# Reordering the seam between routing and the first expert slots in a two-MLP, one-attention kernel

## Chip, core and metric

One NeuronCore of a Trainium2 chip. The metric is the device time of the whole kernel in microseconds. The engines are TensorE (PE; its weight loads are PEld), VectorE (DVE), ScalarE (ACT), GpSimd (POOL) and SyncE (SP, which issues DMAs).

## What is computed

A layer in three parts on x of shape (2, 2048, 256): half of an MLP block, causal attention with one head of 128, and the same MLP block again with the same weights.

```python
x = x + 0.5 * ffn(layernorm(x))
x = x + attention(layernorm(x))
x = x + 0.5 * ffn(layernorm(x))

def ffn(x):                                   # routed MLP, 3 experts, one winner a token
    xln = ln(x, ln1); x = x + sigmoid(xln @ Wr) * (xln @ Wv) @ Wo; state = xln @ Ws
    h = ln(x, ln2)
    conf = sigmoid(h @ conf_w)                # one for each expert
    bids = conf * capital_shares * sigmoid(h @ w_diff) + h @ W_aff
    winner = argmax(bids)
    # expert 0 and 1: square(relu(h @ K_e)) @ V_e; expert 2: (h @ W1 * sigmoid(state @ W2)) @ W3
    return x + expert[winner](h, state) * conf[winner] / (conf[winner] + 1e-6)
```

## The kernel before

Products that need full precision are made from two halves: a tile is split into `hi` (ScalarE rounds) and `lo` (VectorE subtracts), and `passes` runs three matmuls, hi*hi, hi*lo, lo*hi.

An MLP has two phases. **Phase a** goes over 8 groups (`NG`) of 512 tokens: layer norm, gate, second layer norm, and then the routing of each group, spread over the queues by hand. For group g the routing is: `z2` (ScalarE, second norm into `out_rows`), `residual` and `rowz` (the other columns of `out_rows`, on VectorE and GpSimd), `T2` (TensorE turns the rows), `h_hi` and `h_lo` (the split), `bids` (matmul), `bd` (ScalarE copies), `bidT` (turned back), `bid_sum`, `conf` (sigmoid), `gates` (winner, counts), `prefix` (matmul with a triangle), `win`, `rank` (row number, semaphore `posr`) and `scatter` (GpSimd, four indirect DMAs of 128 rows each into `routed_rows`). `stats2` and `rs2` give the second norm's mean and scale.

**Phase b** goes over 18 slots (`NSLOT`) of 256 rows of one expert. The first 8 (`EARLY_SLOTS`) need only the first 5 groups; their table is made in phase a. The tables of the rest (`late_tiles`, `late_places`, `late_starts`, `late_regions`, `late_alone`, `late_numbers`) are made on VectorE during slots 4 to 6, and the last one sets the semaphore `flag`. Slot j is: `z_in` and `row_in` (SyncE loads), `sT(j,0)` and `sT(j,1)` (TensorE turns the rows), `shi` and `slo` (the split), `K(j,0)` and `K(j,1)` (first product, 24 matmuls each, two quarters each), and for each of four quarters `relu` (ScalarE), `square` (ScalarE) or the gate (`sigm` on ScalarE, `gated` on VectorE and ScalarE), `sq` (VectorE, the same square in full) and `hrlo` (GpSimd, the difference); then `V(j)` (second product, 48 matmuls), `orow` (VectorE) and `send` (GpSimd, indirect DMA to the result). `k_in(j)` (GpSimd, 2 x 256 KB) loads the expert's half of the first weights. The quarters are made in the order 2, 3, 1, 0 (`QUARTERS`).

All engines run in order, each with a list of steps written out in the functions below; semaphores tie them. At the start of phase b groups 5, 6 and 7 are still being routed: group 7's last steps stand in slots 3 and 4. SyncE loads slot 8 only when `flag` is set, all groups are scattered, and the pad rows (`pads`, GpSimd, slot 6) are written. Buffers share addresses: `b.x` of group 7 is `x_rows2`, and slot 1's `hr` tile lies over `x_rows2` and `x_rows3`, so writing there waits for `residual(7)` (semaphore `res`) and `rowz(7)` (semaphore `rowz`). `T2` of groups 6 and 7 uses PSUM banks 7 and 5 for the first column and bank 0 for the second; bank 0 is also where `V` writes.

The times below use these names with the group or slot in brackets: `bids(6)`, `V(0)`, `square(1,0)` is slot 1, first quarter made, `h_lo(6,1)` is the second column of group 6, `sT(2,1)` part 1 of slot 2.

## Time and profile before

| | us |
|---|---|
| median of 3 runs | 1070.33 |
| runs | 1067.18 to 1073.81 |
| profiled execution | 1073.81 |
| its span | 1072.1 |
| busy in it: PE / DVE / ACT / POOL | 925.1 / 738.3 / 587.5 / 545.9 |
| mean granted TensorE clock | 0.93 of full speed |

The span runs from the first to the last instruction. A row of the timeline has the start, the length, the engine, the line, what it writes and reads, and in brackets how long the engine was idle before it and what ended that. Lines 431 and 766 are helpers; the tile names tell which step a row belongs to (`v,hr` is V, `slot_zT,k` and `slot_zT,kx` are K). The first MLP takes 0 to about 435 us of the span, attention to about 670, the second MLP the rest.

### The profile page before, as it was taken

What the parts mean: (1) busy time and instruction counts of PE and PEld (TensorE: products, weight loads), DVE (VectorE), ACT (ScalarE), POOL (GpSimd) and SP (SyncE); (2) the same over time, 40 slices, a digit from 0 to 9 for tenths busy, and PEclk for the clock granted to TensorE, in tenths of its full rate; (3) what the DMA queues carried; (4) which work ended last, traced back from release to release, by engine and by line L of the source; (5) the groups of instructions that cost most, each with busy time, mean ns of one, the idle gap of its engine ahead of it and who ended that gap; (6) DMA issues with size and microseconds to landing.
All of it is one profiled execution on the core that took longest, in us unless ns stands there. A gap on an engine that the chain in (4) does not pass through costs nothing.

```text
span 1072.1 us, 20295 instructions
## 1 busy us (share of the span) xinstructions
PE 925.1 (86%) x6490; PEld 853.0 (80%) x6490; DVE 738.3 (69%) x1871; ACT 587.5 (55%) x1279; POOL 545.9 (51%) x656
## 2 busy tenths in 40 slices
PE   7998767979799997788998898888878889799997
PEld 6786657879799887777887787766667779799997
DVE  4679986668766665366776567689976778766663
ACT  3767746463555553256653555586646545455552
POOL 3445766575666666471122001157656476566664
PEclk8978988988899999899999999999979889899998
DMA  7323256354655443220111122204264355555542
GB/s 253 119 86 151 82 196 203 107 180 176 195 168 150 146 141 103 82 64 11 60 60 40 40 79 86 72 21 172 112 193 149 103 195 194 156 159 157 156 137 66
DMA packets 72975, 134.58 MB, mean 126 GB/s; under 512 B 7422, under 2 KB 54398, under 8 KB 72704
## 3 DMA queue, kind: packets, MB, share of 16 engines
q0 software_dynamic: 19232, 73.75, 20.6%
q1 hardware_dynamic: 53632, 59.42, 17.8%
q8 instruction: 62, 1.02, 0.4%
q14 instruction: 49, 0.40, 0.1%
HBM read 89.81 MB, written 44.64 MB: 125 GB/s over the span
## 4 chain that ended last, share of the span: by engine, by line
PE 19%; DVE 19%; issue 8%; POOL 5%; ACT 5%; DMA 2%; POOLq 2%; SPq 0%; DVEq 0%; ACTq 0%
PE bank L431 10%; PE banks4to L1995 3%; PE banks4to L431 2%; DVE state_gate L1467 2%; PE bank L2007 2%; DVE pT_lo L2285 1%; ACT p L2155 1%; POOL out_x L1672 1%; POOLq L1704 1%; DVE chunk_max L2275 1%; POOL attn_x L2383 1%; POOL hr_lo L1665 1%; DVE relu_squared L1469 1%; DMA kx_lo<-first_product_halves 1%; ACT pT_hi L2164 1%
## 5 line engine op out<-in xcount | busy, mean ns | idle before, releaser
L1665 POOL TENSOR_TENSOR hr_lo<-relu_squared,hr_hi 128x512 fp32r<-128x512 f32 (+1 forms) x144 | 178.7, 1254 | 110.5 <-ACT hr_hi L1043 61.3
L431 PE MATMUL bank<-v_hi,hr_hi 128*128 x544 | 161.2, 296 | 22.5 <-POOL hr_lo L1665 19.3
L431 PE MATMUL bank<-v_hi,hr_lo 128*128 x544 | 157.6, 290 | 0.0
L431 PE MATMUL bank<-v_lo,hr_hi 128*128 x544 | 157.3, 289 | 0.0
L1455 DVE TENSOR_TENSOR relu_squared<-relu 128x512 f32<-128x512 f32 (+1 forms) x108 | 100.4, 933 | 56.7 <-ACT relu L1017 35.3
L431 PEld LDWEIGHTS bank<-v_hi,hr_hi 128*128 128x128 f32 x544 | 108.1, 199 | 27.1 <-issue 27.0
L1043 ACT CAST hr_hi<-relu_squared 128x512 fp32r<-128x512 f32 (+1 forms) x36 | 21.4, 596 | 191.9 <-DVE relu_squared L1469 191.9
L431 PEld LDWEIGHTS bank<-v_hi,hr_lo 128*128 128x128 f32 x544 | 108.0, 199 | 0.1
L431 PEld LDWEIGHTS bank<-v_lo,hr_hi 128*128 128x128 f32 x544 | 107.6, 198 | 0.0
L1446 DVE TENSOR_TENSOR slot_zT_lo<-banks4to,slot_zT_hi 128x512 fp32r<-128x512 f32 (+1 forms) x68 | 42.0, 655 | 85.8 <-ACT slot_zT_hi L999 79.3
L1599 POOL DMA_INDIRECT routed_rows<-out_rows,row_index x64 | 65.5, 1023 | 48.0 <-DVE row_index L1199 32.7
L1017 ACT ACTIVATE relu<-bank,slot_k_bias,slot_relu 128x256 f32<-128x256 f32 (+1 forms) x144 | 71.2, 544 | 29.1 <-PE bank L431 22.0
L431 PE MATMUL bank<-slot_zT_hi,kx_hi 128*128 128x256 f32 (+1 forms) x288 | 84.4, 293 | 1.5 <-DMA kx_lo<-first_product_halves 1.5
L1561 POOL TENSOR_SCALAR rsqrt_work<-mean_var 128x4 f32<-128x4 f32 x16 | 5.5, 342 | 154.0 <-DVE mean_var L1114 153.8
L431 PE MATMUL bank<-slot_zT_hi,kx_lo 128*128 128x256 f32 (+1 forms) x288 | 83.2, 289 | 0.0
L431 PE MATMUL bank<-slot_zT_lo,kx_hi 128*128 128x256 f32 (+1 forms) x288 | 83.0, 288 | 0.0
L2155 ACT ACTIVATE p<-banks4to,minus_row_max 128x512 f32<-128x512 f32 (+2 forms) x80 | 49.7, 627 | 35.8 <-DVE minus_row_max L2278 27.7
L1030 ACT ACTIVATE hr_hi<-relu 128x512 fp32r<-128x512 f32 (+1 forms) x108 | 66.1, 612 | 4.1 <-issue 1.8
L2164 ACT CAST pT_hi<-bank 128x512 fp32r<-128x512 f32 (+1 forms) x72 | 39.2, 564 | 41.3 <-PE bank L2007 40.7
L431 PE MATMUL bank<-zT_hi,w_hi 128*128 128x512 f32 x96 | 44.4, 462 | 19.0 <-DVE r_gate L1336 15.8
L2285 DVE TENSOR_TENSOR pT_lo<-bank,pT_hi 128x512 fp32r<-128x512 f32 (+1 forms) x72 | 47.0, 658 | 19.5 <-ACT pT_hi L2164 19.0
L431 PEld LDWEIGHTS bank<-slot_zT_hi,kx_hi 128*128 128x128 f32 x288 | 56.7, 197 | 2.3 <-DMA kx_lo<-first_product_halves 2.3
(334 smaller groups left out, 3158.3 us busy)
## 6 DMA issues: line engine op xcount, KB each, us to landing
kx_hi<-first_product_halves POOLq DMA_DIRECT2D x36, 512.0 KB
kx_lo<-first_product_halves POOLq DMA_DIRECT2D x36, 512.0 KB
slot_z<-routed_rows SPq DMA_DIRECT2D x60, 256.0 KB
slot_row<-routed_rows SPq DMA_DIRECT2D x30, 258.0 KB
attn_x<-x_after_ffn SPq DMA_DIRECT2D x16, 256.0 KB, 2.8
attn_out<-x_after_ffn SPq DMA_DIRECT2D x16, 256.0 KB, 2.7
x_after_attention<-attn_out SPq DMA_DIRECT2D x16, 256.0 KB, 2.1
x_rows<-x_after_attention SPq DMA_DIRECT2D x8, 512.0 KB, 4.4
```

Of the source, the lines that this page charges most:

```text
L431: mm = pe.matmul(outv, w(pw), m(pm), start=(n_first and k == 0), stop=(n_last and k == 2))
L1017: last = act.activation(b.r[n % 2][:, h, 0:m], raw, ACT.Relu, bias=b.kb[:, j, at:at + 1], scale=b.fl[:, j:j + 1])
L1030: act.activation(b.hr[j % 2][0][:, 2 * q:2 * q + 2, 0:m], b.r[n % 2][:, :, 0:m], ACT.Square).then_inc(f["hrhi"], 1)
L1446: dve.tensor_tensor(b.sh[j % 2][1][:, part, :, 0:n], slot_bank(b, j, part).rearrange("p (c n) -> p c n", c=CC)[:, :, 0:n], b.sh[j % 2][0][ ...
L1455: dve.tensor_tensor(b.sq[n % 2][:, :, 0:width(j)], one, one, ALU.mult).then_inc(f["sq"], 1)
L1467: r.link(dve.scalar_tensor_tensor(gate, one, b.fl[:, j:j + 1], gate, ALU.mult, ALU.max))
L1599: pool.indirect_dma_start(routed, bass.IndirectOffsetOnAxis(b.posi[g % 2][:, t:t + 1].bitcast(U32), 0), b.rows[g % 2][:, t, :], None).then ...
L1665: pool.tensor_tensor(b.hr[j % 2][1][:, 2 * q:2 * q + 2, 0:m], b.sq[n % 2][:, :, 0:m], b.hr[j % 2][0][:, 2 * q:2 * q + 2, 0:m].bitcast(F32) ...
L1995: mm = pe.matmul(out[:, at:at + n], b.kq[pw][:, q, 0, t * P:(t + 1) * P], part, start=(k == 0 and i == 0 and not last), stop=(k == 2), ski ...
L2155: act.activation(b.p[s % 2][t][:, c * KEYS:c * KEYS + w], bank(("S", s, t, c))[:, 0:w], ACT.Exp, bias=b.nbias[:, s % 2, t:t + 1], accum_ou ...
L2164: act.copy(b.pT[m % 2][0][:, 0:w], b.bank(m % 2)[:, 0:w]).then_inc(a["pthi"], 1)
L2285: dve.tensor_tensor(b.pT[m % 2][1][:, 0:w], b.bank(m % 2)[:, 0:w], b.pT[m % 2][0][:, 0:w].bitcast(F32), ALU.subtract).then_inc(a["ptlo"], 1)
```

## The change

Steps are moved in the lists of all engines, `T2` and `h_hi`/`h_lo` of groups 6 and 7 are split into columns, and some waits move with them.

- TensorE: `prefix(5)` and the columns of `T2(6)` come earlier and apart; `bids(6)` moves behind `sT(2)`, directly ahead of `V(0)`; `prefix(6)` moves ahead of `V(1)`; the first column of `T2(7)` moves ahead of `K(3,0)`. Second columns use bank 5 in place of bank 0, and wait for what frees it.
- ScalarE: `z2(7)` moves ahead of `square(1,0)`, which now waits for `residual(7)` and `rowz(7)` (before: `square(1,2)`); `h_hi(6,0)`, `h_hi(6,1)`, `bd(6)`, `conf(6)` and `h_hi(7)` move.
- VectorE: `win(5)` and `rank(5)` come before `sq(0,1)` and `stats2(7)` after `slo(1)`; `residual(7)` comes earlier; `h_lo(6,1)` stands behind `gated(1)`; `bid_sum(6)` and `gates(6)` move into slot 2; `late_regions` moves from slot 5 to slot 6 and `late_numbers` to the end of slot 6.
- GpSimd: `scatter(5)` comes before `rs2(7)`, `rowz(7)` before all of slot 1's `hrlo`; the wait for group 7 in `hrlo` moves to the first quarter. In the first MLP the nine `v_lo` pieces go three by three behind `scatter(2)` to `scatter(4)`.
- Memory: `x_rows2` and `x_rows3` change places.

```diff
--- before.py
+++ after.py
@@ -122,7 +122,7 @@
             return nc.alloc_sbuf_tensor_at(name, [P, *shape], dt, offset=base + 4 * word)
 
 
-        b.x = [at(f"x_rows{i}", w, [GT, C]) for i, w in enumerate((0, 1024, 4608, 5632, 23056))]
+        b.x = [at(f"x_rows{i}", w, [GT, C]) for i, w in enumerate((0, 1024, 5632, 4608, 23056))]
         b.bd = at("bids_columns", 2048, [GROUP])
         b.zT = [[at(f"zT{i}_{p}", w + 1024 * k, [CC, GROUP], F32R) for k, p in enumerate(("hi", "lo"))]
                 for i, w in enumerate((2560, 6656))]
@@ -479,7 +479,7 @@
 
 def turned_bank(b, g, c):
 
-    return b.bank({NG - 1: (5, 0), NG - 2: (7, 0)}.get(g, (0, 1))[c])
+    return b.bank({NG - 1: (5, 5), NG - 2: (7, 5)}.get(g, (0, 1))[c])
 
 
 def routing_tensor(pe, b, f, s):
@@ -493,12 +493,12 @@
                 if c == 0:
                     pe.wait_ge(f["posr"], g)
                 else:
-                    pe.wait_ge(f["orow"], 2)
+                    pe.wait_ge(f["hlo"], 2 * g + 1)
             elif g == NG - 2:
                 if c == 0:
                     pe.wait_ge(f["x2"], 2 * NG)
                 else:
-                    pe.wait_ge(f["slo"], 3)
+                    pe.wait_ge(f["posr"], g)
             elif c == 0 and g + 4 <= NG:
                 pe.wait_ge(f["zlo"], 2 * (g + 4))
             elif c == 0:
@@ -672,26 +672,28 @@
 def ffn_b_tensor(pe, b, f, s):
     r, slot, last = routing_tensor(pe, b, f, s), slot_tensor(pe, b, f, s), NG - 1
     slot.K(0, 0)
+    r.prefix(last - 2)
     slot.K(0, 1)
     slot.sT(1, 0)
     slot.sT(1, 1)
-    r.prefix(last - 2)
+    r.T2(last - 1, (0,))
     slot.K(1, 0)
-    r.T2(last - 1)
+    r.T2(last - 1, (1,))
     slot.K(1, 1)
-    r.bids(last - 1)
     slot.sT(2, 0)
     slot.sT(2, 1)
+    r.bids(last - 1)
     slot.V(0)
     r.bidT(last - 1)
     slot.K(2, 0)
     slot.K(2, 1)
     slot.sT(3, 0)
     slot.sT(3, 1)
+    r.prefix(last - 1)
     slot.V(1)
-    r.prefix(last - 1)
+    r.T2(last, (0,))
     slot.K(3, 0)
-    r.T2(last)
+    r.T2(last, (1,))
     slot.K(3, 1)
     slot.sT(4, 0)
     slot.sT(4, 1)
@@ -808,13 +810,11 @@
     def V(j):
         pe.wait_ge(f["hrlo"], 4 * j + 4)
         if j == 0:
-            pe.wait_ge(f["hlo"], 2 * (NG - 1))
+            pe.wait_ge(f["slo"], 3)
             if s:
                 pe.wait_ge(s.v_lo, V_ITEMS)
         else:
             pe.wait_ge(f["orow"], j)
-            if j == 2:
-                pe.wait_ge(f["hlo"], 2 * NG)
         row = pe.value_load(b.slots[0:1, 2, j:j + 1], min_val=0, max_val=CC + HC)
         for t in range(tiles_of(j)):
             for n, h in enumerate((4, 5, 6, 7, 2, 3, 0, 1)):
@@ -1006,8 +1006,8 @@
             act.wait_ge(f["early"], 1)
         if j == EARLY_SLOTS:
             act.wait_ge(f["flag"], 1)
-        if j == 2 and n == 0:
-            act.wait_ge(f["hrhi"], 4 * j - 1)
+        if j == 1 and n >= 2:
+            act.wait_ge(f["hrhi"], 4 * j + n - 1)
         if 4 * j + n >= 2:
             act.wait_ge(f["sq"], 4 * j + n - 1)
         for h in range(2):
@@ -1022,7 +1022,7 @@
     def square(j, n):
         q, m = QUARTERS[n], width(j)
         act.wait_ge(f["relu"], 4 * j + n + 1)
-        if n == 2 and j == 1:
+        if n == 0 and j == 1:
             act.wait_ge(f["res"], NG)
             act.wait_ge(f["rowz"], NG)
         if n == 0 and j >= 2:
@@ -1056,31 +1056,33 @@
     sigm(0)
     square(0, 2)
     relu(0, 3)
+    r.h_hi(last - 1, (0,))
     gated(0)
     relu(1, 0)
+    relu(1, 1)
+    r.z2(last, range(GT))
     square(1, 0)
-    relu(1, 1)
     square(1, 1)
-    r.h_hi(last - 1)
+    r.h_hi(last - 1, (1,))
     relu(1, 2)
     sigm(1)
+    square(1, 2)
     relu(1, 3)
     shi(2, 0)
     shi(2, 1)
+    gated(1)
     r.bd(last - 1)
-    r.conf(last - 1)
-    r.z2(last, range(GT))
-    square(1, 2)
-    gated(1)
     for j in range(2, NSLOT):
         relu(j, 0)
         square(j, 0)
-        if j == 4:
+        if j == 2:
+            r.conf(last - 1)
+        elif j == 3:
+            r.h_hi(last, (1,))
+        elif j == 4:
             r.conf(last)
         relu(j, 1)
         square(j, 1)
-        if j == 3:
-            r.h_hi(last)
         relu(j, 2)
         sigm(j)
         square(j, 2)
@@ -1089,7 +1091,9 @@
             shi(j + 1, 0)
             shi(j + 1, 1)
         gated(j)
-        if j == 3:
+        if j == 2:
+            r.h_hi(last, (0,))
+        elif j == 3:
             r.bd(last)
         if s and 0 <= j - EARLY_SLOTS - 1 < A_ITEMS:
             act.wait_ge(s.a, 16)
@@ -1486,57 +1490,62 @@
     r.gates(last - 2)
     r.x2(last)
     sq(0, 0)
-    r.stats2(last)
     r.win(last - 2)
+    r.rank(last - 2)
     sq(0, 1)
     slo(1, 0)
     slo(1, 1)
-    r.rank(last - 2)
+    r.stats2(last)
     sq(0, 2)
     gated(0)
     sq(1, 0)
-    r.h_lo(last - 1)
+    r.h_lo(last - 1, (0,))
     sq(1, 1)
+    r.residual(last)
     slo(2, 0)
     slo(2, 1)
     sq(1, 2)
-    r.bid_sum(last - 1)
     gated(1)
-    r.residual(last)
+    r.h_lo(last - 1, (1,))
     orow(0)
-    r.gates(last - 1)
     for j in range(2, NSLOT):
         sq(j, 0)
-        if j == 3:
-            r.h_lo(last)
+        if j == 2:
+            r.bid_sum(last - 1)
+        elif j == 3:
+            r.h_lo(last, (1,))
         sq(j, 1)
-        if j == 4:
+        if j == 2:
+            r.gates(last - 1)
+        elif j == 4:
             r.gates(last)
         elif j == 5:
             r.late_places()
         elif j == 6:
+            r.late_regions()
             r.late_alone()
-            r.late_numbers()
         if j + 1 < NSLOT:
             slo(j + 1, 0)
             slo(j + 1, 1)
-        if j == 2:
-            r.win(last - 1)
         sq(j, 2)
         gated(j)
         if j == 2:
+            r.win(last - 1)
             r.rank(last - 1)
         elif j == 4:
             r.win(last)
             r.rank(last)
         orow(j - 1)
-        if j == 3:
+        if j == 2:
+            r.h_lo(last, (0,))
+        elif j == 3:
             r.bid_sum(last)
         elif j == 4:
             r.late_tiles()
         elif j == 5:
             r.late_starts()
-            r.late_regions()
+        elif j == 6:
+            r.late_numbers()
         if s and 0 <= j - EARLY_SLOTS - 2 < A_ITEMS:
             split_lo(dve, attention_plan(b), j - EARLY_SLOTS - 2, j - EARLY_SLOTS - 1, s.a_hi, s.a_lo)
     orow(NSLOT - 1)
@@ -1631,12 +1640,12 @@
             rowz(k - 1)
         if k + 3 < NG:
             rs1(k + 3)
-        if s and 4 <= k < 7:
-            v_lo(2 * (k - 4), 2 * (k - 3))
         if k == NG - 2:
             pool.drain()
         if k >= 2:
             scatter(k - 2)
+        if s and 4 <= k < 7:
+            v_lo(3 * (k - 4), 3 * (k - 3))
     pool.wait_ge(f["early"], 1)
     if s:
         for one in s.stored:
@@ -1645,8 +1654,6 @@
     rowz(NG - 2)
     k_in(1)
     rs2(NG - 2)
-    if s:
-        v_lo(6, V_ITEMS)
     tail = Named()
     tail.rs2, tail.rowz, tail.scatter, tail.pads, tail.k_in = rs2, rowz, scatter, pads, k_in
     return tail
@@ -1659,7 +1666,7 @@
         q, m = QUARTERS[n], width(j)
         pool.wait_ge(f["hrhi"], 4 * j + n + 1)
         pool.wait_ge(f["sq"], 4 * j + n + 1)
-        if j < 2 and n == 2:
+        if j < 2 and n == 0:
             pool.wait_ge(f["res"], NG - 1 + j)
             pool.wait_ge(f["z2"], NG - 1 + j)
         pool.tensor_tensor(b.hr[j % 2][1][:, 2 * q:2 * q + 2, 0:m], b.sq[n % 2][:, :, 0:m],
@@ -1674,17 +1681,15 @@
                                     ).then_inc(f["o_out"][p], 16)
 
     hrlo(0, 0)
+    hrlo(0, 1)
+    tail.scatter(last - 2)
     tail.rs2(last)
-    hrlo(0, 1)
-    tail.k_in(2)
     hrlo(0, 2)
     hrlo(0, 3)
-    tail.scatter(last - 2)
-    hrlo(1, 0)
-    hrlo(1, 1)
+    tail.k_in(2)
     tail.rowz(last)
-    hrlo(1, 2)
-    hrlo(1, 3)
+    for n in range(4):
+        hrlo(1, n)
     pool.drain()
     tail.k_in(3)
     send(0)
```

## Rows read from the trace of the kernel before

**Rows 1.** Windows of both seams: stretch, length, busy us of each engine, PEclk, DMA share, GB/s

```profile
162.00:300.00 138.00, 117.46 (x875) 115.36 (x876) 100.58 (x257) 70.17 (x147) 86.52 (x88) 0.88 0.53 170
797.00:935.00 138.00, 116.37 (x880) 113.98 (x879) 100.22 (x263) 70.10 (x147) 83.33 (x87) 0.89 0.53 168
```

**Rows 2.** Timeline of TensorE, second seam, first matmul after each gap

```profile
821.44 0.50 PE L518 MATMUL banks4to<-hT_hi,w_bid 128*128 128x512 f32 x1 [3.45 <-DVE hT_lo L1139]
...
838.80 0.39 PE L431 MATMUL bank<-v_hi,hr_hi 128*128 x1 [1.00 <-POOL hr_lo L1665]
...
852.30 0.45 PE L507 MATMUL banks4to<-ident_sb,out_rows 128*128 128x128 f32 x1 [4.30 <-DVE row_index L1199]
...
866.73 0.39 PE L431 MATMUL bank<-slot_zT_hi,k_hi 128*128 128x256 f32 x1 [0.55 <-issue]
...
917.01 0.58 PE L431 MATMUL bank<-slot_zT_hi,k_hi 128*128 128x256 f32 x1 [5.51 <-DVE slot_zT_lo L1446]
```

**Rows 3.** Chain in order of time (start, us, what): V(0)

```profile
824.16 6.57 PE bank L431 x48
```

**Rows 4.** Windows of stretches behind gaps, and of the last ten slots

```profile
852.00:860.00 8.00, 7.70 (x45) 7.47 (x46) 3.85 (x8) 7.33 (x17) 5.49 (x6) 0.70 0.56 137
...
917.00:925.00 8.00, 7.99 (x49) 7.99 (x50) 6.14 (x10) 4.21 (x9) 3.01 (x3) 0.71 0.47 144
925.00:1056.00 131.00, 124.60 (x997) 122.41 (x996) 77.37 (x108) 69.25 (x153) 81.66 (x80) 0.96 0.52 151
```

**Rows 5.** Timeline of VectorE, second seam

```profile
806.61 1.40 DVE L1356 BATCH_NORM_STATS2 bn_parts<-y_rows 128x6 f32<-128x256 f32 x4
...
808.34 0.14 DVE L1181 CAST out_rows<-tok_sb 128x4 int32<-128x4 f32 x1
...
809.50 0.68 DVE L1455 TENSOR_TENSOR relu_squared<-relu 128x512 f32<-128x512 f32 x1
...
811.31 0.16 DVE L1192 TENSOR_TENSOR winner_rank<-banks4to,table_sb 128x12 f32<-128x12 f32 x1
...
811.98 0.69 DVE L1455 TENSOR_TENSOR relu_squared<-relu 128x512 f32<-128x512 f32 x1
...
847.99 0.69 DVE L1455 TENSOR_TENSOR relu_squared<-relu 128x512 f32<-128x512 f32 x1
...
850.78 0.69 DVE L1469 TENSOR_TENSOR relu_squared<-relu,state_gate 128x512 f32<-128x512 f32 x1
...
909.50 3.21 DVE L1307 TENSOR_TENSOR table_work_slots<-table_work_slots 128x11 f32<-128x11 f32 x1
```

**Rows 6.** Timeline of GpSimd, second seam

```profile
808.51 0.20 POOL L1575 TENSOR_SCALAR rsqrt_work<-mean_var 128x4 f32<-128x4 f32 x1 [0.38 <-DVE mean_var L1360]
...
810.35 1.27 POOL L1665 TENSOR_TENSOR hr_lo<-relu_squared,hr_hi 128x512 fp32r<-128x512 f32 x1
811.81 0.64 POOL L1622 DMA_DIRECT2D kx_hi<-first_product_halves  x1 [0.18 <-issue]
...
817.98 1.34 POOL L1599 DMA_INDIRECT routed_rows<-out_rows,row_index  x1 [0.17 <-issue]
...
822.18 0.97 POOL L1599 DMA_INDIRECT routed_rows<-out_rows,row_index  x1 [0.30 <-DVE relu_squared L1455]
...
827.58 2.19 POOL L1589 TENSOR_SCALAR out_rows<-x_rows,rsqrt_work 128x256 f32<-128x256 f32 x4 [1.89 <-DMA routed_rows<-out_rows,row_index]
```

**Rows 7.** Timeline of ScalarE, slot 3

```profile
856.84 1.02 ACT L1017 ACTIVATE relu<-bank,slot_k_bias,slot_relu 128x256 f32<-128x256 f32 x2 [0.60 <-PE bank L431]
...
859.70 1.10 ACT L999 CAST slot_zT_hi<-banks4to 128x512 fp32r<-128x512 f32 x2
```

**Rows 8.** Timeline of SyncE's DMA queue: the load of slot 8

```profile
920.45 0.94 SPq L1729 DMA_DIRECT2D slot_z<-routed_rows  x2
```

**Rows 9.** Timeline of GpSimd and ScalarE, first MLP, phase a

```profile
164.36 3.76 POOL L1613 TENSOR_TENSOR v_lo<-raw_v_lo,v_hi 128x512 fp32r<-128x512 f32 x3
...
121.79 2.07 ACT L855 ACTIVATE out_rows<-y_rows,rsqrt_work 128x256 f32<-128x256 f32 x4
```

## Prediction

> **What bounds the kernel now.** I read the page first (its slices and its chain). The chain has no single owner: TensorE leads with matmul groups, VectorE is close behind, then GpSimd. The change touches the seam where the last token groups (6 and 7) are routed while the first expert slots already run, and it does so in both MLPs. The windows set the two seams side by side: 117.46 and 116.37 us of TensorE work in 138 us each [rows 1]. They behave alike, so I replay the second one and double it.
>
> TensorE's timeline of that seam shows where it sits idle, and for whom [rows 2]: 3.45 us for `hT_lo` ahead of `bids(6)`, 1.00 for `hr_lo` ahead of V(1), 4.30 for `row_index` ahead of `T2(7)`, 0.55 ahead of `K(4,0)`, 5.51 for `slot_zT_lo` ahead of `K(7)`. V(0) runs from 824.2 to 830.7 [rows 3]. The windows show what idling costs besides: in undisturbed slots 997 matmuls take 124.6 us, 0.125 each, at a granted clock of 0.96; behind the 4.30 and the 5.51 gap the clock is 0.70 and 0.71, and 45 and 49 matmuls take 7.70 and 7.99 us in place of 5.6 and 6.1 [rows 4]. So each of these two gaps costs 2 us more than its length. After slot 7 the kernel keeps one pace (131 us for the last ten slots [rows 4]), and the page's chain there passes through GpSimd's drain, `out_x` and `hr_lo` and VectorE's `state_gate`: what is lost at the seam is not caught up later.
>
> **The change, step by step.** TensorE's queue is in order. The new order puts `bids(6)` directly ahead of V(0), and `bids(6)` waits for both columns of `h_lo(6)`. The second column now stands on VectorE behind `gated(1)`. So V(0) waits until slot 1 is all but finished. When is that?
>
> *GpSimd.* On VectorE, `sq(0,1)` no longer stands behind `stats2(7)` (806.61 to 808.34, 1.73 us) but behind `rank(5)` (811.31 to 811.98, 0.67), with `win(5)` (1.16) ahead of it as before: 809.50 - 1.73 + 0.67 = 808.4, done at 809.1 [rows 5]. Then come `hrlo(0,1)`, 1.27, to 810.4; `scatter(5)`, its four issues from 817.98 to 822.18 + 0.97, so 5.2 us and 0.2 to start, to 815.8; `rs2(7)`, 808.51 to 810.35, to 817.7; two `hr_lo`, to 820.3; `k_in(2)`, two issues of 0.64 and 0.2 to start, to 821.9; `rowz(7)`, 2.19, to 824.1 [rows 6]. I write 824.5, because `residual(7)` now runs beside it. The scatter's rows must have landed by then: before, the last issue stood at 822.18 and `rowz(7)` was let go at 827.58, 5.4 later; now that is 814.8 + 5.4 = 820.2, hidden under the `hr_lo`.
>
> *ScalarE.* `square(1,0)` now waits for `rowz(7)` and `residual(7)`; before, that wait stood two quarters further back, at `square(1,2)`. Everything queued behind it stands too: two squares and `h_hi(6,1)` at about 0.55 each, then relu, sigmoid, square, relu (856.84 to 859.70, 2.86 us) and the first `shi(2)`, half of 1.10 [rows 7]: 5.1 us, to 829.6.
>
> *VectorE.* `slo(2,0)` and `slo(2,1)` are queued ahead of `sq(1,2)`, so they hold it until `shi(2)` is there: 1.2 us; then `sq` and `gated` (847.99 to 850.78 + 0.69, 3.5 us) [rows 5], then `h_lo(6,1)`, 0.7: 835.0. `bids(6)` and the fill behind it take 1.6; V(0) starts at 836.6 in place of 824.2, 12.4 later. The gap ahead of it is 13 us (822 to 835), so 2 us of lost clock follow, where about 1 was paid before (its 48 matmuls took 6.57 us in place of 6.0 [rows 3], `bids(6)` the rest). V(0) ends at 844.1, 13.4 late.
>
> *From V(0)'s end to K(4,0)* took 36.0 us (830.7 to 866.73). What goes: the gaps of 1.00, 4.30 and 0.55 and 2.1 of lost clock, 8.0 together. What comes: `prefix(6)`, now ahead of V(1), waits for `gates(6)`. From K(2,0) at 844.5: a quarter of a slot 1.5, relu 1.0, `sq` 0.7, `bid_sum` and `conf` 0.7, relu 1.0, `sq` 0.7, some fourteen small instructions 0.2 apart and 0.3 of hand-overs give 853.2, while `sT(3)` ends at 851.4: 1.9 us. `T2(7,0)`, now ahead of K(3,0), waits for `rank(6)`, which is behind `gated(2)` and `win(6)`: about 861.0, and V(1) ends at 859.5: 1.6. `bidT(7)` waits for `bd(7)` behind `gated(3)`: 1.1. Hand-overs 0.6. Together 5.2, net -2.8, so K(4,0) is at 877.3, 10.6 late. From K(4) to K(6) the order and its neighbours are the old ones, and the 10.6 stays.
>
> *Late tables.* `late_numbers` leaves the path of `slo(7)`. K(7) can then follow V(5) without its 5.51 us gap and without the 2 us of clock: 7.5 if all of it is kept. But `sT(8)` is next on TensorE. It needs slot 8's rows, and their load was issued at 920.45 [rows 8], after two things: the pad rows, which GpSimd issues at the same place of slot 6 as before, and the flag, which `late_numbers` sets and which now comes behind `gated(6)` and `orow(5)`. Thirteen small instructions (2.6 us) from about 916.4 in the old frame give 919; if GpSimd's `hr_lo` holds them, as it held one table instruction for 3.21 us [rows 5], 921. So TensorE waits one step later instead. What remains is GpSimd's gain in slot 6, where `sq(6,2)` and `gated(6)` no longer stand behind the tables. Bounds 0 (the load binds) and 7.5; I take 2.0, since the load is the nearer row.
>
> *First MLP alone.* `v_lo` moves behind the scatters: three pieces, 3.76 us, ahead of `rs2(4)`, whose reader `z2(4)` starts at 121.79 [rows 9], right after `rs2(4)` ends. Bounds 0 and 3.5; short gaps behind it on ScalarE and VectorE take up most, I take 1.0. The place it frees ahead of `hrlo(0,0)` was idle anyway: 0. The swap of two `x` buffers moves addresses, not instructions, and bank 5 in place of 0 for `T2` costs nothing but the waits above: 0.
>
> *A rule against one move.* `scatter(5)`'s four issues took 0.97 to 1.34 us each [rows 6], when VectorE had little to do; now they run beside `stats2`, `slo`, `sq` and `gated(0)`. Were each held by one VectorE instruction of 0.69 us [rows 5], V(0) would be 2.8 us later, 5.5 over both MLPs; by the rows nothing is added, and the sum takes nothing. The Trainium skill (SBUF — State Buffer, "Who interferes with whom") says that a VectorE instruction in a 2-port mode locks GpSimd out for its whole length, descriptor writing included. The same page (SBUF — State Buffer, "A bandwidth-pool intuition that's wrong (but worth ruling out)") has 620 ns for such a DMA alone and 3100 beside a copy; at that ratio, an estimate, the four would take some 15 us more. No row here shows a hold of that size.
>
> **Sum.** Per MLP 13.4 - 2.8 - 2.0 = 8.6; twice is 17.2; with the 1.0 it is 18.2 us. The profiled execution took 1073.8 us (span 1072.1), so 1092.0. It lies 3.5 above the median of the runs, 1070.3, which becomes 1088.5.
>
> **Rivals.**
> *A, faster: the cut loop pays.* Before, `gated(1)` waited through `bid_sum(6)` for V(0). That loop is gone, and so are the gaps at `T2(7)` and K(7). If V(0) kept its place, what is left is -2.8 and -2 to -7.5 per MLP: 1051 to 1062. It decides once V(0) is less than about 4.8 us late. Against it: the steps in front of `rowz(7)` sum to 15 us, each from a row.
> *B, little change: the late part pays in full.* K(7)'s gap and clock stay away: 10.6 - 7.5 = 3.1 per MLP, 1070.3 + 7.2 = 1077.5. For it: the gap is real; against it: the load of slot 8.
> *C, slower still: contention.* Each scatter issue held once (2.8), `rowz(7)` doubled by VectorE's work beside it (2.0), nothing gained late: 10.6 + 4.8 = 15.4 per MLP, 1070.3 + 31.8 = 1102.
>
> **How the numbers follow.** My forecast (1081 to 1098) 0.64, A 0.08, B (up to 1081) 0.15, C (above 1098) 0.13. The range 1075 to 1101 leaves out A and parts of B and C, about 0.2. A measurement of this kernel tells about 1%, 10.7 us, from no change: faster 0.08, same 0.15, slower 0.77.
>
> **What would show it.** Right: a gap of 10 us or more on TensorE ahead of `bids(6)`, released by `hT_lo`; GpSimd's `rowz(7)` ending some 7 us after the relu of slot 1's first quarter; V(0) about 12 us later after K(0) than before; the 4.30 gap replaced by three smaller ones; the 5.51 gap ahead of K(7) gone and a new one ahead of `sT(8)`; all of it in both MLPs. Wrong: V(0) within 5 us of its old place, or slots 8 and on starting earlier than before. Then I have overrated what the order of the queues costs.

## The result, and the profile after

The changed kernel took 1107.6 us (median of 4 runs, 1106.64 to 1108.64) beside 1070.6 for the kernel before: a ratio of 1.035 [1.031, 1.038], 37 us slower. The forecast was 18.2 slower, and 1107.6 lies above its range. The profiled execution has a span of 1106.7 us (1072.1 before) and a mean granted clock of 0.913 (0.930 before).

Both MLPs lost the same. From the first matmul of `K(0,0)` in the first MLP to the same matmul in the second it took 652.75 us in place of 635.51, and from there to the end 286.6 in place of 269.4: 17.2 each. Below, all places are told for the second MLP, in us behind the start of its `K(0,0)` (802.70 before, 820.09 after, read from TensorE's timeline).

The groups of TensorE's waits, whole execution (engine, what waits, for whom: total, times, longest):

```profile
PE banks4to L518 <- DVE hT_lo L1143: 32.3, 6, 12.9
...
PE banks4to L768 <- DMA slot_z<-routed_rows: 18.3, 4, 7.1
PE banks4to L530 <- DVE winner_bf L1180: 17.1, 8, 3.5
```

`bids` waited 11.6 us for `hT_lo` before and waits 32.3 now, `prefix` 10.9 and now 17.1. The 18.3 for slot rows is new among the large groups, and `T2(7)`'s 8.5 for `row_index` is gone from them. TensorE's timeline gives the places (start, us, what, gap and releaser); it answers to [rows 2]:

```profile
839.65 1.11 PE L768 MATMUL banks4to<-ident_sb,slot_z 128*128 128x128 f32 x4 [4.07 <-DVE hT_lo L1143]
853.68 0.80 PE L518 MATMUL banks4to<-hT_hi,w_bid 128*128 128x512 f32 x1 [12.91 <-DVE hT_lo L1143]
...
872.36 0.19 PE L530 MATMUL banks4to<-winner_bf,tri_sb 128*128 128x12 bf16 x1 [2.52 <-DVE winner_bf L1180]
873.23 0.58 PE L431 MATMUL bank<-v_hi,hr_hi 128*128 x1 [0.64 <-issue]
...
897.22 0.66 PE L524 MATMUL banks4to<-ident_sb,bids_columns 128*128 128x128 f32 x4 [1.35 <-ACT bids_columns L871]
...
944.99 0.58 PE L431 MATMUL bank<-slot_zT_hi,k_hi 128*128 128x256 f32 x1 [3.12 <-DVE slot_zT_lo L1450]
...
960.60 0.69 PE L768 MATMUL banks4to<-ident_sb,slot_z 128*128 128x128 f32 x2 [7.06 <-DMA slot_z<-routed_rows]
```

The gaps of 3.45 and 4.30 have given way to one of 12.91 and smaller ones; a gap of 4.07 us for `h_lo(6,0)` ahead of `sT(2,1)`, which the prediction does not have, stands right in front of the 12.91; the 5.51 ahead of `K(7)` shrank to 3.12, and a new one of 7.06 stands ahead of `sT(8)`. The windows (columns as in [rows 1]) show the seam 17 us longer for the same work (116.34 us of TensorE in 155 us, 116.37 in 138 before), two stretches at a low granted clock (0.66 and 0.64), and the last 131 us:

```profile
814.40:969.40 155.00, 116.34 (x849) 113.38 (x850) 99.88 (x256) 70.60 (x147) 86.12 (x88) 0.84 0.46 148
...
873.00:882.00 9.00, 8.77 (x53) 8.77 (x53) 6.42 (x18) 0.62 (x1) 3.82 (x4) 0.66 0.03 4
945.00:953.00 8.00, 8.00 (x45) 8.00 (x46) 7.83 (x22) 3.60 (x7) 3.98 (x4) 0.64 0.31 123
...
970.00:1101.00 131.00, 122.15 (x1009) 120.45 (x1009) 73.07 (x108) 70.15 (x158) 79.53 (x79) 0.99 0.47 139
```

The loop in front of `bids(6)` can be laid beside [rows 5 to 7]. GpSimd's timeline of the changed kernel:

```profile
827.58 1.27 POOL L1672 TENSOR_TENSOR hr_lo<-relu_squared,hr_hi 128x512 fp32r<-128x512 f32 x1 [2.25 <-DVE relu_squared L1459]
829.03 1.14 POOL L1608 DMA_INDIRECT routed_rows<-out_rows,row_index  x1 [0.18 <-issue]
...
833.01 1.03 POOL L1608 DMA_INDIRECT routed_rows<-out_rows,row_index  x1 [0.30 <-issue]
...
839.66 3.55 POOL L1598 TENSOR_SCALAR out_rows<-x_rows,rsqrt_work 128x256 f32<-128x256 f32 x4
```

ScalarE's timeline there:

```profile
843.32 1.15 ACT L1030 ACTIVATE hr_hi<-relu 128x512 fp32r<-128x512 f32 x2 [4.85 <-POOL out_rows L1598]
...
847.69 1.11 ACT L999 CAST slot_zT_hi<-banks4to 128x512 fp32r<-128x512 f32 x2
...
855.79 0.69 ACT L871 ACTIVATE bids_columns<-banks4to,bid_bias 128x512 f32<-128x512 f32 x1 [2.12 <-PE banks4to L518]
```

And VectorE's:

```profile
824.10 1.25 DVE L1187 TENSOR_TENSOR gate_work<-winner_conf 128x4 f32<-128x4 f32 x1
...
848.35 1.29 DVE L1450 TENSOR_TENSOR slot_zT_lo<-banks4to,slot_zT_hi 128x512 fp32r<-128x512 f32 x2 [6.63 <-ACT slot_zT_hi L999]
...
852.94 0.68 DVE L1143 TENSOR_TENSOR hT_lo<-banks4to,hT_hi 128x512 fp32r<-128x512 f32 x1
```

Read it from the top: `hr_lo(0,1)` ends at 828.85, the four scatter issues at 834.04, `rowz(7)` at 843.21; only then is `square(1,0)` let go (843.32), `shi(2)` follows at 847.69, `slo(2)` at 848.35, `h_lo(6,1)` at 852.94, `bids(6)` at 853.68. The order of the links is the one that was forecast.

The late part begins on VectorE's timeline, with the table instruction that was held (it is in `late_alone`), `slo(7)`, the first instruction of `late_numbers` and the last one ahead of the flag:

```profile
939.67 3.22 DVE L1311 TENSOR_TENSOR table_work_slots<-table_work_slots 128x11 f32<-128x11 f32 x1
...
943.98 1.29 DVE L1450 TENSOR_TENSOR slot_zT_lo<-banks4to,slot_zT_hi 128x512 fp32r<-128x512 f32 x2
...
950.09 1.25 DVE L1209 TENSOR_SCALAR slot_relu<-slot_expert_over 128x11 f32<-128x11 f32 x1
...
953.38 0.16 DVE L1230 CAST slot_numbers<-slot_first_tile 128x11 int32<-128x11 f32 x1
```

The timeline of SyncE's queue has slot 8's rows:

```profile
954.85 0.94 SPq L1734 DMA_DIRECT2D slot_z<-routed_rows  x2
```

GpSimd's has the issue of slot 8's weights:

```profile
954.82 0.58 POOL L1631 DMA_DIRECT2D kx_hi<-first_product_halves  x1 [3.51 <-issue]
```

### The profile page after: what moved, and what is told of

It reads as the page before. It is cut to its first block, busy times and chain, and to the rows that moved or that the text cites. A ratio compares the mean times of both kernels' runs of the same rounds, so it can differ in the third digit from the quotient of the medians.

```text
span 1106.7 us, 20301 instructions
## 1 busy us (share of the span) xinstructions
PE 926.6 (84%) x6490; PEld 853.2 (77%) x6490; DVE 737.5 (67%) x1871; ACT 587.9 (53%) x1279; POOL 547.5 (49%) x656
## 4 chain that ended last, share of the span: by engine, by line
PE 19%; DVE 18%; issue 8%; POOL 5%; ACT 5%; DMA 2%; POOLq 2%; SPq 0%; DVEq 0%; ACTq 0%
PE bank L431 10%; PE banks4to L2000 3%; PE banks4to L431 3%; DVE state_gate L1471 2%; DVE pT_lo L2290 2%; PE bank L2012 1%; ACT p L2160 1%; DVE chunk_max L2280 1%; POOL attn_x L2388 1%; POOL out_x L1679 1%; POOLq L1709 1%; DVE relu_squared L1459 1%; POOL hr_lo L1672 1%; DMA slot_z<-routed_rows 1%; ACT relu L1017 1%
## 5 line engine op out<-in xcount | busy, mean ns | idle before, releaser
L431 PE MATMUL bank<-v_hi,hr_hi 128*128 x544 | 163.7, 301 | 19.9 <-POOL hr_lo L1672 14.9
L431 PE MATMUL bank<-v_hi,hr_lo 128*128 x544 | 160.1, 294 | 0.0
L431 PE MATMUL bank<-v_lo,hr_hi 128*128 x544 | 159.9, 294 | 0.0
L1459 DVE TENSOR_TENSOR relu_squared<-relu 128x512 f32<-128x512 f32 (+1 forms) x108 | 96.7, 898 | 73.4 <-ACT relu L1017 48.0
L431 PEld LDWEIGHTS bank<-v_hi,hr_hi 128*128 128x128 f32 x544 | 111.1, 204 | 23.3 <-issue 23.0
L431 PEld LDWEIGHTS bank<-v_hi,hr_lo 128*128 128x128 f32 x544 | 110.8, 204 | 0.3
L431 PEld LDWEIGHTS bank<-v_lo,hr_hi 128*128 128x128 f32 x544 | 110.3, 203 | 0.0
L768 PE MATMUL banks4to<-ident_sb,slot_z 128*128 128x128 f32 x256 | 38.1, 292 | 26.4 <-DMA slot_z<-routed_rows 18.3
```

What stands on the lines that cost most here:

```text
L431: mm = pe.matmul(outv, w(pw), m(pm), start=(n_first and k == 0), stop=(n_last and k == 2))
L768: mm = pe.transpose(slot_bank(b, j, part)[:, c * SLOT + t * P:c * SLOT + (t + 1) * P], b.sz[j % 2][:, part, t, c * P:(c + 1) * P], b.ident[:])
L1459: dve.tensor_tensor(b.sq[n % 2][:, :, 0:width(j)], one, one, ALU.mult).then_inc(f["sq"], 1)
```

## The experiments

The theory after the result has two halves. Early: `bids(6)` ahead of V(0) waits for a loop through slot 1 (scatter(5), `rowz(7)`, `square(1,0)`, `slo(2)`, `h_lo(6,1)`), and what follows it waits in turn. Late: `late_numbers` behind `gated(6)` and `orow(5)` lets slot 8's rows come too late. The rivals are those written into the expectations. This table sums up the runs; the places are those of one profile each, second MLP, and each ratio is against runs of the kernel before on the same chip.

| kernel | median us | ratio to before | V(0) ends | K(4,0) | V(5) ends | K(8,0) |
|---|---|---|---|---|---|---|
| before | 1070.6 | 1 | 28.0 | 64.0 | 108.8 | 128.7 |
| after | 1107.6 | 1.035 [1.031, 1.038] | 42.7 | 78.2 | 121.8 | 148.9 |
| bids_behind_v0 | 1099.0 | 1.025 [1.021, 1.029] | 28.5 | 71.3 | 115.0 | 142.2 |
| column_early | 1095.7 | 1.021 [1.016, 1.026] | 29.0 | 71.5 | 114.9 | 141.9 |
| square_wait_back | 1101.8 | 1.028 [1.026, 1.031] | 39.1 | 74.5 | 118.1 | 145.1 |
| slo2_later | 1103.0 | 1.030 [1.028, 1.033] | 41.1 | 76.9 | 120.6 | 147.6 |
| after_tables_back | 1101.0 | 1.026 [1.022, 1.030] | 43.3 | 77.9 | 121.5 | 140.9 |
| before_tables_moved | 1080.0 | 1.007 [1.004, 1.011] | 29.0 | 64.9 | 109.6 | 137.5 |
| four_parts_back | 1082.3 | 1.011 [1.008, 1.015] | 30.3 | 66.9 | 111.5 | 131.3 |

**Is it V(0) behind bids(6)?** The changed kernel with TensorE's queue at this place turned round:

```diff
-    r.bids(last - 1)
     slot.V(0)
-    r.bidT(last - 1)
+    r.bids(last - 1)
     slot.K(2, 0)
+    r.bidT(last - 1)
```

> The changed kernel with one step moved on TensorE: bids(6) behind V(0), and bidT(6) behind K(2,0). Theory 1 (the whole early loss is TensorE's queue standing at bids(6) for the second column of h_lo(6)): V(0) starts about 20.5 us after K(0,0) as before the change (35.5 in the changed kernel), TensorE then waits about 6.5 us behind V(0) for the same column, and V(0)'s own 7 us are won in each MLP: 1107.6 - 14.6 = 1093 us. Rival (V(0)'s place does not matter, slot 1's gate and GpSimd pace the seam anyway): within 2 us of 1107.6.

It took 1099.0, between the 1093 of the theory and the 1107.6 of the rival. V(0) is back at its old place, yet V(1) starts at 47.4 (36.1 before, 53.1 after). TensorE's timeline of this kernel, second MLP:

```profile
851.75 0.79 PE L518 MATMUL banks4to<-hT_hi,w_bid 128*128 128x512 f32 x1 [5.25 <-DVE hT_lo L1143]
```

`bids(6)` itself did not come earlier (33.7 here, 33.6 after); the wait moved from V(0) to the place behind it. So the position ahead of V(0) is 8.6 us of the loss by the medians, 10.8 by the ratios, and the late `h_lo(6,1)` costs on.

**Is it the late second column?** The changed kernel with `h_hi(6,1)` and `h_lo(6,1)` put early again:

```diff
     relu(1, 0)
+    r.h_hi(last - 1, (1,))
     relu(1, 1)
...
     square(1, 1)
-    r.h_hi(last - 1, (1,))
...
     r.h_lo(last - 1, (0,))
+    r.h_lo(last - 1, (1,))
     sq(1, 1)
...
     gated(1)
-    r.h_lo(last - 1, (1,))
     orow(0)
```

> The changed kernel with the second column of h_hi(6) and h_lo(6) moved forward on ScalarE (behind relu(1,0)) and VectorE (behind h_lo(6,0)); nothing else. Theory 1 (the place of that column behind gated(1) makes V(0) late): bids(6) runs at about 21 and V(0) at about 22 us after K(0,0), 13 less than in the changed kernel, and most of the early loss goes: 1070.6 + 2 * (1 + 4.1) = about 1081 us. Rival (square(1,0)'s wait for rowz(7) and the scatter in front of it cost the time wherever the column stands): 1098 us or more, with V(0) early but V(1) and K(3) as late as in the changed kernel.

1095.7, between the two. `bids(6)` is at 20.2 and V(0) at 22.1, but now `bidT(6)` waits, since `bd(6)` stands on ScalarE behind the cast of `gated(1)`. TensorE's timeline:

```profile
855.52 1.11 PE L524 MATMUL banks4to<-ident_sb,bids_columns 128*128 128x128 f32 x4 [4.69 <-ACT bids_columns L871]
```

ScalarE's timeline of the same kernel:

```profile
854.26 0.62 ACT L1043 CAST hr_hi<-relu_squared 128x512 fp32r<-128x512 f32 x1 [4.25 <-DVE relu_squared L1473]
854.79 0.68 ACT L871 ACTIVATE bids_columns<-banks4to,bid_bias 128x512 f32<-128x512 f32 x1
```

`h_lo(6,1)` and `bd(6)` both stand behind `gated(1)`; lifting the first shows the next.

**What do the links cost?** Two runs shorten the loop at one link each. In the first, the wait for `rowz(7)` and `residual(7)` is back two quarters later, on both engines, and with it the addresses of the two `x` buffers:

```diff
-        if n == 0 and j == 1:
+        if n == 2 and j == 1:
             act.wait_ge(f["res"], NG)
             act.wait_ge(f["rowz"], NG)
```

> The changed kernel with x_rows2 and x_rows3 back at their old addresses and the waits for residual(7) and rowz(7) back at square(1,2) and hrlo(0/1,2); the order of all queues stays as changed. Theory 1 (ScalarE's stand at square(1,0) is part of the 13 us before bids(6)): ScalarE reaches the wait 3.3 us further on, V(0) is 3.3 us earlier in each MLP, 1101 us. Rival (rowz(7) itself sets the time, wherever the wait stands): within 1 us of 1107.6.

In the second, `slo(2)` stands behind the column:

```diff
-    slo(2, 0)
-    slo(2, 1)
     sq(1, 2)
     gated(1)
     r.h_lo(last - 1, (1,))
+    slo(2, 0)
+    slo(2, 1)
```

> The changed kernel with slo(2,0) and slo(2,1) moved on VectorE behind h_lo(6,1). Theory 1 (these two steps hold sq(1,2) and gated(1) until shi(2), behind four quarters on ScalarE, is there): h_lo(6,1) and V(0) come 2.5 us earlier in each MLP, 1102.6 us. Rival (gated(1) is held by relu(1,3) anyway): at most 0.5 us each, 1106.6.

1101.8 and 1103.0, each as expected; the gap ahead of `bids(6)` is 9.75 and 9.76 in place of 12.91. So both links lie on the path. By its time alone the second would not be clear, as its interval overlaps that of the changed kernel; the gap shows it.

**What do the tables cost?** The tables alone, taken out of the change and put into the kernel before:

```diff
         elif j == 6:
+            r.late_regions()
             r.late_alone()
-            r.late_numbers()
...
             r.late_starts()
-            r.late_regions()
+        elif j == 6:
+            r.late_numbers()
```

> The changed kernel with late_regions and late_numbers back at their old places. Theory 1 (the moved tables cost time, because the flag comes later, slot 8's load with it, and sT(8) waits 7 us): the 5.5 us gap before K(7) is back, the 7.1 us gap before sT(8) is gone, about 4.1 us won in each MLP: 1099.5 us. Rival (the tables' move gains 2 us a MLP as I forecast and the loss is all from the early steps): 1111.6 us.

> The kernel before with only late_regions and late_numbers at their new places. Theory 1: the same 4.1 us a MLP lost without any of the early steps: 1070.6 + 8.2 = 1078.8 us, with no gap before K(7) or a shorter one and one of about 7 us before sT(8). Rival (what I forecast: a gain of 2 us a MLP): 1066.6 us.

Alone they cost 0.7% [0.4, 1.1], 7.7 us, where the prediction had a gain of 4. Taken back in the changed kernel they give 6.6 us of its median. The stretch from V(5)'s end to the end of the second MLP says the same: 160.6 us in the kernel before, 165.8 with the tables moved alone, 164.8 in the changed kernel, 161.2 there with the tables back. In the kernel before with the tables moved, `K(7)` still waits 3.08 us, and then, on TensorE's timeline:

```profile
938.09 1.33 PE L766 MATMUL banks4to<-ident_sb,slot_z 128*128 128x128 f32 x5 [8.65 <-DMA slot_z<-routed_rows]
```

SyncE's queue in the same kernel:

```profile
931.80 0.93 SPq L1730 DMA_DIRECT2D slot_z<-routed_rows  x2
```

The rows land 6.3 us after their issue. `kx_hi(8)` was issued at 931.77, at the same instant, so a second cause was open: do the rows land late because 1 MB of weights is fetched beside them (`kx_hi` and `kx_lo`, 512 KB each in the profile's list of DMA issues; the 2 x 256 KB named for `k_in` further up are too small)?

```diff
-        if j + 2 < NSLOT:
+        if j + 2 < NSLOT and j != 6:
             tail.k_in(j + 2)
         send(j - 1)
+        if j == 6:
+            tail.k_in(j + 2)
```

> The changed kernel with GpSimd's k_in(8) moved behind send(5), so the 512 KB of weights of slot 8 are issued about 2.6 us later than slot 8's rows in place of in the same instant. Theory 1 (flag releases both at once and they collide, which stretches the rows' way from about 4 to 5.8 us): the gap before sT(8) falls from 7.1 to about 5.3 us in each MLP, 1107.6 - 3.6 = 1104 us. Rival (the rows are simply asked for late, the weights do not matter): the gap stays at 7.1 us and the time at 1107.6.

1107.9, ratio 1.035 [1.032, 1.038]: no change. But the edit moved less than it was meant to: `kx_hi(8)` was issued at 954.70, 0.40 us behind the rows. SyncE's queue of this kernel:

```profile
954.30 0.94 SPq L1736 DMA_DIRECT2D slot_z<-routed_rows  x2
```

Its TensorE:

```profile
958.53 0.69 PE L768 MATMUL banks4to<-ident_sb,slot_z 128*128 128x128 f32 x2 [7.18 <-DMA slot_z<-routed_rows]
```

The rows were there 4.2 us after their issue (5.75 in the changed kernel), and TensorE's gap stayed at 7.18, since TensorE too came to `sT(8)` sooner: 7.3 us behind the start of `K(7)` in place of 8.6. Whether the two transfers slow each other is not settled by it. The time of the issue is what the table runs move: from 920.45, 8.95 us behind V(5)'s end [rows 8], to 954.85, 13.0 behind it.

**Do the parts add up?** `column_early` and `after_tables_back` in one, with the waits of `square_wait_back` and one step that none of them has, `bd(6)` ahead of `gated(1)`:

```diff
     shi(2, 1)
+    r.bd(last - 1)
     gated(1)
-    r.bd(last - 1)
```

> The changed kernel with four of its parts undone at once: h_hi(6,1) and h_lo(6,1) stand ahead of slot 1's work again, bd(6) ahead of gated(1), the addresses of x_rows2 and x_rows3 and with them the waits for res and rowz are back at quarter 2 of slot 1, and late_regions and late_numbers are at their old places. If the parts lie in different waits, their gains add: the column alone took 1107.6 to 1095.7, the waits alone took off 5.9, the tables 6.6, and TensorE's 4.69 us of waiting for bids_columns, which stood ahead of bidT(6) when only the column was early, goes in both MLPs; the waits for res overlap with the column's gain, so 1107.6 - 11.9 - 6.6 - 2 x 3.7 = 1082, and no gap ahead of bidT(6) or sT(8). Rival: what is left of the change (T2 in halves, rank(5) early, scatter(5) and rowz(7) ahead of slot 1's hrlo on GpSimd) holds V(1) at 46 us behind K(0,0), where it stood when only the column was early; then only the tables add, and it stays at or above 1088.

1082.3, as the sum said: 25 of 37 us. The 7.4 that the sum has for `bd(6)` is read from a gap; no run has that step alone. What is left is 1.1% [0.8, 1.5]. TensorE's timeline shows where some of it stands: `sT(2,1)` waits for `h_lo(6,0)`, and V(0) ends at 30.3 in place of 28.0; `prefix(6)` ahead of V(1) still waits, and V(1) then starts at 40.5 in place of 36.1 and lasts 8.5 us in place of 6.0.

```profile
826.00 1.11 PE L768 MATMUL banks4to<-ident_sb,slot_z 128*128 128x128 f32 x4 [4.70 <-DVE hT_lo L1143]
...
844.83 0.19 PE L530 MATMUL banks4to<-winner_bf,tri_sb 128*128 128x12 bf16 x1 [2.17 <-DVE winner_bf L1180]
```

The first of these waits is the 4.07 of the changed kernel. There `h_lo(6,0)` stands on VectorE behind `sq(1,0)`, which started at 837.33 after 4.12 us of waiting for GpSimd's `hr_lo`, and that `hr_lo` stood behind `scatter(5)` and `rs2(7)`. No run puts `scatter(5)` back, so what this early scatter costs by itself is not shown.

**What does v_lo cost?** The kernel before with only this move on GpSimd, of all nine pieces:

```diff
-        if s and 4 <= k < 7:
-            v_lo(2 * (k - 4), 2 * (k - 3))
...
             scatter(k - 2)
+        if s and 4 <= k < 7:
+            v_lo(3 * (k - 4), 3 * (k - 3))
...
-    if s:
-        v_lo(6, V_ITEMS)
```

> The kernel before with the six v_lo items of GpSimd issued three at a time behind scatter(k-2), as the change has them, and nothing else. The prediction priced this move at +1.0 us, in the first MLP alone: then 1072 beside about 1071. Rival, by the changed kernel's trace, where K(0,0) of the first MLP starts 0.15 us later than in the kernel before: no difference that three rounds can show, within 0.5 us.

1074.4 beside 1070.9, ratio 1.0025 [1.0006, 1.0044]: 2.7 us, 0.6 to 4.7. The profiles point the same way. In the five profiled kernels with `v_lo` at its old place, the first MLP's `K(0,0)` starts at 162.4 to 168.1 us, mean 165.4; in the nine with it moved at 167.3 to 172.2, mean 170.5. One pair, 167.19 and 167.34, had suggested nothing.

**Three tries at a faster kernel.** First the kernel before with `rank(6)` directly behind `win(6)`, against the 4.30 us ahead of `T2(7)`:

```diff
             r.win(last - 1)
+            r.rank(last - 1)
         sq(j, 2)
         gated(j)
-        if j == 2:
-            r.rank(last - 1)
```

> The kernel before with one step moved on VectorE: rank(6) directly behind win(6), ahead of sq(2,2) and gated(2). It leaves out nothing. Theory 1 (the 4.3 us gap before T2(7) is the queue of VectorE, rank(6)'s input has been ready for 3 us): the gap falls to below 1 us, its lost clock of 2 us goes too, and after giving a part back at the next waits about 4 us stay in each MLP: 1070.6 - 8 = 1062.6 us. Rival (the next wait, prefix(7) behind gates(7) or GpSimd's chain, takes it back whole): 1070.6.

Ratio 1.000 [0.998, 1.002]. The wait was for two things, and the second had stood behind the first, as TensorE's timeline shows:

```profile
843.49 0.63 PE L507 MATMUL banks4to<-ident_sb,out_rows 128*128 128x128 f32 x4 [0.88 <-DVE row_index L1199]
847.65 1.02 PE L507 MATMUL bank<-ident_sb,out_rows 128*128 128x128 f32 x4 [3.54 <-DVE slot_out L1479]
```

Then with `orow(1)` moved too, and the whole column of group 7 (`h_hi(7)` ahead of `gated(2)`, `h_lo(7)` behind it):

```diff
             r.rank(last - 1)
+            orow(j - 1)
         sq(j, 2)
         gated(j)
+        if j == 2:
+            r.h_lo(last)
```

> A version that means to be faster than the kernel before: there TensorE waits 4.30 us ahead of T2(7) for row_index, and with rank(6) alone moved forward the second half of T2(7) waited 3.54 us for slot_out instead. Here rank(6) and orow(1) both stand behind win(6) and ahead of sq(2,2), h_hi(7) ahead of gated(2) on ScalarE, and h_lo(7) behind gated(2) on VectorE. Theory: both halves of T2(7) then run right behind row_index and slot_out, about 3 us earlier, h_lo(7) is ready at 854.5 in the place of 857.1, and V(2) starts 2 to 4 us earlier in each MLP: 1064 to 1067. Rival: gated(2) and with it relu(3,*) end 1.9 us later, since rank(6) and orow(1) stand ahead of them, and slot 3's chain gives it all back by V(3): 1070 to 1074.

1072.6, ratio 1.002 [1.000, 1.004]. V(2) does start at 54.0 in place of 57.2, but `bidT(7)` then waits behind the cast of `gated(3)`, as `bidT(6)` did above. TensorE's timeline:

```profile
868.18 1.12 PE L524 MATMUL banks4to<-ident_sb,bids_columns 128*128 128x128 f32 x4 [5.04 <-ACT bids_columns L871]
```

And with `bd(7)` ahead of `gated(3)`:

> The version of the run before this one (rank(6) and orow(1) ahead of sq(2,2), h_hi(7) ahead of gated(2), h_lo(7) behind it) with one step more: bd(7) stands ahead of gated(3) on ScalarE. In that run V(2) started 3.2 us earlier behind K(0,0) than in the kernel before (54.0 in the place of 57.2), but TensorE then waited 5.04 us ahead of bidT(7) for bids_columns, whose instruction stood behind the cast of gated(3) at 866.92, while ScalarE was idle from 862.0 on; K(4,0) came 2.3 us later than before (66.3 against 64.0). Theory: bd(7) at 862.0 gives bidT(7) at 61 and K(4,0) 2 to 3 us earlier than in the kernel before, in both MLPs: 1064 to 1067. Rival: K(4,0) is earlier, but win(7) on VectorE sets V(3) as before (a gap of 3.48 us ahead of prefix(7)), and the time stays within 1069 to 1073.

1070.1 beside 1072.9, ratio 0.998 [0.995, 1.000]: at most half a per cent. In the first MLP `K(4,0)` is at 60.5, 4.0 earlier than in the kernel before, and V(3) at 75.8 where it was at 76.0; in the second, too, the win goes into the wait for `win(7)`, on TensorE's timeline:

```profile
873.23 0.19 PE L530 MATMUL banks4to<-winner_bf,tri_sb 128*128 128x12 bf16 x1 [7.31 <-DVE winner_bf L1176]
```

The gap there was 3.48 before. No kernel of this study beats the kernel before by more than a measurement tells.

## Why the prediction was wrong, point by point

The direction and the first mechanism were right: V(0) is late through the loop that was written down, link by link, with one more wait, the 4.07 us ahead of `sT(2,1)`, hidden in front of it. The size was not. In spans, each MLP lost 17.2 us where the sum had 8.6:

| term per MLP | predicted | measured |
|---|---|---|
| V(0)'s end | +13.4 | +14.7 |
| V(0)'s end to K(4,0) | -2.8 | -0.5 |
| K(4,0) to V(5)'s end | 0 | -1.2 |
| late tables, to the end | -2.0 | +4.2 |
| sum | 8.6 | 17.2 |

**The step that failed: "Bounds 0 (the load binds) and 7.5; I take 2.0".** This is 6.2 of the missing 8.6 us, and the only term with a wrong sign. The prediction had found that slot 8's rows hang on the flag and that "TensorE waits one step later instead", but it took the load's old place as the worst case. No reason excluded a loss. Three things went wrong in it. The flag came later: by the prediction's upper estimate 921 in the old frame, 9.5 us behind V(5)'s end, and in fact at 953.54, 11.7 behind it. `late_numbers` began at 950.09, 8.2 behind V(5)'s end, where the prediction had 916.4, 4.9 behind it; it then took 3.45 us, 1.25 of it in one instruction that stood beside an `hr_lo`. The rows needed 5.75 us to land behind an issue at 954.85, and nothing was set aside for that: before, `sT(8)` did not wait for them. And the wait that was to vanish did not: in the kernel before `late_numbers` held `slo(7)` for 2.5 us only (913.48 to 916.00), and what held it ahead of that, the table instruction of 3.2 us in `late_alone`, kept its place. Its end goes with GpSimd's: 1.2 us behind V(5)'s end before, 1.0 now. So `K(7)` kept 3.12 of its 5.51 us, and the stretch behind it ran at a granted clock of 0.64. The upper bound of 7.5 was out of reach as well. The two runs of the tables agree with this reading in both directions. K(8,0) is 7.2 us later against V(5)'s end; 3.0 of that came back by the end, where the last ten slots ran at 0.99 in place of 0.96.

**"V(0) ends at 844.1, 13.4 late"**: mis-sized by 1.3. `rowz(7)` measured 3.55 us where 2.19 plus 0.4 had been set, with `sq(1,1)` and `residual(7)` on VectorE beside it (that they stretched it is likely, not shown), and `hrlo(0,1)` came 1.1 late, because one instruction of `win(5)` took 1.25 us (824.10) beside GpSimd's `hr_lo`. The scatter, `rs2`, the two `hr_lo` and `k_in(2)` together took 0.7 us less than their terms.

**"What comes ... together 5.2"**: mis-sized by 2.3. The gap ahead of `prefix(6)` was 2.52 for 1.9 and that ahead of `bidT(7)` 1.35 for 1.1; the 1.6 ahead of `T2(7,0)` did not appear. Not priced was the clock behind the 2.52 gap: V(1) lasted 8.6 us in place of 6.0, in a stretch with a granted clock of 0.66: until 878.9 its matmuls followed each other every 0.21 us, at the lower level of the clock, and then every 0.12. The prediction had read from [rows 4] that a gap costs clock too and charged it for the gap of 13 us only.

**"v_lo ... I take 1.0"**: mis-sized; the run gives 2.7 (0.6 to 4.7), the mean of the profiles 5. Its upper bound of 3.5 was nearer.

**Rival A** (1051 to 1062: V(0) keeps its place and the cut loop pays) fell even on its own ground: with V(0) back in place, `K(4,0)` was still 7.3 and 7.5 us late, and 1099.0 and 1095.7 were measured. **Rival B** (the late part pays in full) was wrong in sign. **Rival C**, 1102, came nearest in size but mostly for another reason: of its parts `rowz(7)` grew by 1.4 of the 2.0 it was given; the scatter issues took 1.14, 0.98, 0.96 and 1.03 us from 829.03 to 834.04, with `stats2(7)`, `sq` and `gated(0)` beside them. So they were not held. The estimate of some 15 us by the Trainium skill (SBUF — State Buffer, "A bandwidth-pool intuition that's wrong (but worth ruling out)") did not come true for these four; the figure there is for a VectorE copy beside the DMA, and no copy ran beside these.

## What to carry to other kernels

A move that takes work off one wait puts it behind another; price what the moved instruction now stands behind, and what was queued behind its old result, with the landing time of the transfer it releases. If the bound of a term is "nothing gained", ask for a reason why nothing can be lost before leaving it as the bound. A gap that names one releaser can have a second one right behind it: in the three tries at a faster kernel, lifting one wait showed the next each time, and the time hardly moved.

## What the runs showed of the hardware

Some small VectorE instructions were held until GpSimd's queue paused. The 128x11 instruction at 939.67 ended at 942.89; GpSimd had an indirect DMA's issue until 940.30 and two `hr_lo` from 940.33 to 942.86. The same is seen in `before_column_bd_early`, where the held instruction is the one that TensorE's 7.31 us gap waits for. VectorE's timeline of that kernel:

```profile
869.86 0.16 DVE L1175 CAST winner_bf<-winner_counts 128x12 bf16<-128x12 f32 x1
869.93 3.24 DVE L1176 CAST winner_bf<-winner_counts 128x3 bf16<-128x3 f32 x1
```

And GpSimd's:

```profile
869.60 1.02 POOL L1673 DMA_INDIRECT out_x<-slot_out,token_index  x1 [0.30 <-issue]
870.63 2.50 POOL L1666 TENSOR_TENSOR hr_lo<-relu_squared,hr_hi 128x512 fp32r<-128x512 f32 x2
```

It ended at 873.17 and the pair at 873.13, so a cast of 128x3 took 3.24 us in place of 0.16. In the fourteen profiles 57 VectorE instructions of at most 15 elements a partition took 2.85 to 3.24 us; each started while GpSimd issued an indirect DMA and ended 0.03 to 0.05 us behind the end of a GpSimd instruction. Not every small instruction is held: in the changed kernel two ran in 0.20 and 0.22 us beside the same DMA issue (939.29 and 939.42), and the reciprocals that started inside an `hr_lo` took 0.18 us as elsewhere. The Trainium skill (SBUF — State Buffer, "Who interferes with whom") has the port pair that the two engines share locked for a whole instruction of the one that came first. The traces agree that the other stands still, but here the hold lasted over two instructions of GpSimd in a row. No run took it away, so that it is the port is argued, not shown.
